# The rows of s and t by way of bfloat16 parts, and new queues for the first two tiles, in a fused graph attention and expert kernel

### What is the reference?

```python
inp = layernorm(x)                      # x: 1354 x 256
h = inp @ W
Wh1, Wh2 = h @ a[:256], h @ a[256:]     # the kernel's s and t, one number a node each
e = leaky_relu(Wh1 + Wh2.T, 0.2)        # 1354 x 1354
mask = adj > 0
p  =  softmax(where(mask,  e, -1e12), axis=1)
pn = -softmax(where(mask, -e, -1e12), axis=1)
x = x + elu(concat([p @ inp, pn @ inp], 1) @ wtrans)

flat = layernorm(layernorm(x)) * ln_scale + ln_bias
out_shared = swiglu(flat @ shared_in.T) @ shared_out.T + shared_b
# gates: the best of 2 groups, in it the top 2 of 4 experts, their softmax weights in comb
h_expert = swiglu(flat @ expert_in.T)   # one hidden layer for all 8 experts
x = x + out_shared + cnt @ expert_b + sum(comb[:, e] * (h_expert @ expert_out[e].T) for e in range(8))
```

### Which lines change?

The row of t (times 0.2) and the row of s are no longer made by 36 products of 128 x 128 with up to 512 columns (st_row). The columns of both are split on VectorE into three bfloat16 parts each, transposed into six rows, copied by ScalarE, and spread over the partitions by a product with a 6 x 128 matrix of zeros and ones (pick) that sums three of the rows: three products for t, three for s. The largest scores of tile 0 are read straight from PSUM (t_ps) rather than from t_row, and the second half of tile 0's mask goes from ScalarE to GpSimd. The columns come ahead of the first maxima. The products by wt_hi of two tiles of v run before the low part of weight 0 is needed. The order of the queues of all five engines through tiles 0 and 1, and of the weights' transfers, is new; shifts(2, 0), shifts(2, 1) and attend(2, 0) come ahead of flat_transposes(1). Filler products: after the sixth transpose of the input 1 instead of 4, and 6 more, 3 among the column products and 3 ahead of the transposes of the parts. Normalisation constants are made in four groups instead of five. The banks of PSUM of these stages move accordingly. Tiles 3 to 10 are as before.

The diff, cut to the queues and the new functions:

```diff
-        BY_POOL = [2, 3, 5, 10, 12]
+        BY_POOL = [5, 3, 2, 10, 12]
...
+                    sp.dma_start(m[T_PART:SHIFT, :], part_rows[0:3, :]).then_inc(t_rows_in, 16)
+
+            def load_x_rows():
...
+            load_weight(4)
+            load_weight(3)
+            load_part_rows()
+            load_x_rows()
+            load_weight(7)
+            load_adj(2)
+            load_weight(2)
             load_weight(6)
+            load_weight(11)
+            load_weight(10)
             load_weight(8)
-            sp.wait_ge(t_rows_done, 1)
-            sp.wait_ge(prep_chain, 2)
-            for m in madj:
-                sp.dma_start(m[T_PART:SHIFT, :], t_rows[:, :]).then_inc(t_rows_in, 16)
-            sp.wait_ge(inp_ready, BY_ACT_ROWS)
-            sp.wait_ge(inp_scaled, T - BY_ACT_ROWS)
-            for a, b in ROW_PARTS:
-                sp.dma_start(xall[a:b, 0:T - 1, :], x[0:(T - 1) * R, :].rearrange("(t p) c -> p t c", p=R)[a:b]).then_inc(x_rows, 16)
-            for a, b in LAST_PARTS:
-                sp.dma_start(xall[a:b, T - 1, :], x[(T - 1) * R + a:(T - 1) * R + b, :]).then_inc(x_rows, 16)
+            load_weight(12)
             load_weight(9)
...
-            weight_split(2)
+            pool.wait_ge(tcols, 3)
+            pool.wait_ge(madj_sign, 1)
+            nc.gpsimd.tensor_scalar(madj[0][0:R, 0:N], madj[0][0:R, 0:N], BIG, -BIG, ALU.mult, ALU.add).then_inc(first_mask, 1)
+            weight_split(5)
             pool.wait_ge(inp_tr, T)
             pool.wait_ge(wa_ready, 1)
             nc.gpsimd.memset(p_hi.rearrange("p u s (j i) -> p (u s j) i", i=P)[:, :, R:P], 1.0)
             nc.gpsimd.memset(p_lo.rearrange("p u s (j i) -> p (u s j) i", i=P)[:, :, R:P], 0.0).then_inc(pads, 1)
             pool.wait_ge(mcol_ready, 1)
             weight_split(3)
-            weight_split(5)
             lows(0, 0)
+            pool.wait_ge(mcol_ready, 2)
             lows(0, 1)
             lows(0, 2)
+            weight_split(2)
             lows(1, 0)
             rstd(0)
-            pool.wait_ge(y_ready, 1)
             lows(1, 1)
             flat_low(0)
+            weight_low(10)
+            hid_low(0, 0)
             lows(1, 2)
-            hid_low(0, 0)
-            weight_low(10)
             hid_low(0, 1)
-            pool.wait_ge(mcol_ready, 3)
             weight_low(12)
...
 
+            act.wait_ge(inp_h, T)
             row_sums(0, 1, 0)
-            act.wait_ge(s_mm, 1)
-            nc.scalar.activation(s_row[:, 0:512], s_ps, ACT.Copy, scale=1.0 / (X_SCALE * W_SCALE)).then_inc(rows_done, 1)
+            weight_hi(0)
+            mask(0)
+            act.wait_ge(part_rows_tr, 1)
+            nc.scalar.activation(part_rows[:, :], part_rows_ps[0:6, 0:NP], ACT.Copy).then_inc(part_rows_done, 1)
+            bias_high()
+            weight_hi(1)
             act.wait_ge(inp_l, T)
             row_sums(1, 1, 1)
             v_high(0)
+            act.wait_ge(s_mm, 1)
+            nc.scalar.activation(s_row[:, 0:512], s_ps, ACT.Copy).then_inc(rows_done, 1)
             v_high(1)
-            act.wait_ge(tcols, 2)
-            act.wait_ge(rows_done, 2)
+            v_high(2)
+            act.wait_ge(tcols, 3)
+            act.wait_ge(rows_done, 1)
             ramps(0, 0, 4)
-            v_high(2)
-            act.wait_ge(t_rows_tr, 1)
-            nc.scalar.activation(t_rows[:, :], t_rows_ps[0:3, 0:NP], ACT.Copy).then_inc(t_rows_done, 1)
-            ramps(0, 4, 8)
+            mrow_copy(0)
+            act.wait_ge(prep_chain, 2)
+            nc.scalar.activation(t_row[:, 0:N], t_ps[:, 0:N], ACT.Copy).then_inc(rows_done, 1)
             v_high(3)
-            mrow_copy(0)
-            v_high(4)
             mask(1)
             exps(0, 0)
+            ramps(0, 4, 8)
             highs(0, 0)
+            v_high(4)
+            ramps(0, 8, T)
             v_high(5)
             v_high(6)
-            ramps(0, 8, T)
             exps(0, 1)
             highs(0, 1)
+            weight_hi(4)
             v_high(7)
-            v_high(8)
-            weight_hi(1)
+            mrow_copy(1)
             exps(0, 2)
             highs(0, 2)
+            v_high(8)
+            ramps(1, 0, 4)
             v_high(9)
             v_high(10)
-            ramps(1, 0, 4)
-            mrow_copy(1)
             ramps(1, 4, 8)
             exps(1, 0)
             highs(1, 0)
-            ramps(1, 8, T)
-            weight_hi(4)
+            mask(2)
             elu_part(0)
+            weight_hi(6)
             exps(1, 1)
             highs(1, 1)
-            weight_hi(6)
-            bias_high()
+            ramps(1, 8, T)
+            weight_hi(7)
+            weight_hi(8)
+            act.wait_ge(ln_scaled, 1)
+            flat_scale(0)
             rest_of_s()
-            act.wait_ge(ln_scaled, 1)
-            first_tile()
-            for t in range(2, T - 1):
+            flat_high(0)
+            exps(1, 2)
+            weight_scaled(10)
+            route_exp(0)
+            tanhs(0, 0)
+            weight_hi(9)
+            highs(1, 2)
+            hid_high(0, 0)
+            cnt_copy(0)
+            tanhs(0, 1)
+            ramps(2, 0, T)
+            hid_high(0, 1)
+            weight_scaled(12)
+            mrow_copy(2)
+            weight_hi(11)
+            elu_part(1)
+            weight_hi(13)
...
@@ -885,17 +926,18 @@
                 nc.vector.scalar_tensor_tensor(out=st_col[:, :, :], in0=st_cols_ps[:, :, :, 0], scalar=1.0 / (X_SCALE * W_SCALE),
                                                in1=st_col[:, :, :], op0=ALU.mult, op1=ALU.add).then_inc(tcols, 1)
                 dve.wait_ge(tcols, 1)
+
+                r, q = rest[:, 0, :, :], rest[:, 1, :, :]
+                nc.vector.tensor_scalar(r[:, :, 0], st_col[:, :, 1], SLOPE, None, ALU.mult)
+                link(nc.vector.tensor_copy(r[:, :, 1], st_col[:, :, 0]))
+                link(nc.vector.tensor_copy(row_parts[:, :, :, 0], r))
+                link(nc.vector.tensor_tensor(q, r, row_parts[:, :, :, 0], ALU.subtract))
+                link(nc.vector.tensor_copy(row_parts[:, :, :, 1], q))
+                nc.vector.tensor_tensor(row_parts[:, :, :, 2], q, row_parts[:, :, :, 1], ALU.subtract).then_inc(tcols, 1)
                 nc.vector.scalar_tensor_tensor(out=t_ramp[:, :], in0=st_col[:, :, 1], scalar=1.0 - SLOPE, in1=t_pad[:, :],
                                                op0=ALU.mult, op1=ALU.add).then_inc(tcols, 1)
                 nc.vector.tensor_scalar(slope_s[:, :], st_col[:, :, 0], -SLOPE, None, ALU.mult)
 
-                r, q = t_rest[:, 0, :], t_rest[:, 1, :]
-                link(nc.vector.tensor_scalar(r, st_col[:, :, 1], SLOPE, None, ALU.mult))
-                link(nc.vector.tensor_copy(t_parts[:, :, 0], r))
-                link(nc.vector.tensor_tensor(q, r, t_parts[:, :, 0], ALU.subtract))
-                link(nc.vector.tensor_copy(t_parts[:, :, 1], q))
-                nc.vector.tensor_tensor(t_parts[:, :, 2], q, t_parts[:, :, 1], ALU.subtract).then_inc(tcols, 1)
-
             prep = Chain(dve, prep_chain, PREP_STEPS)
 
...
-                dve.wait_ge(madj_ready, t + 1)
+                if t == 0:
+                    dve.wait_ge(first_mask, 1)
+                else:
+                    dve.wait_ge(madj_ready, t)
 
             top, neg_bottom = stat[:, 8:9], stat[:, 9:10]
 
             def prepare_max(t, s):
 
                 hold()
-                prep.link(nc.vector.tensor_tensor_reduce(out=ttr_out[:, :], in0=madj[t % 2][:, 0:N], in1=t_row[:, 0:N], scale=1.0,
+                slope_t = t_ps if t == 0 else t_row
+                prep.link(nc.vector.tensor_tensor_reduce(out=ttr_out[0:R, :], in0=madj[t % 2][0:R, 0:N], in1=slope_t[0:R, 0:N], scale=1.0,
                                                          scalar=-2 * BIG, op0=(ALU.add, ALU.subtract)[s], op1=ALU.max,
-                                                         accum_out=(top, neg_bottom)[s]))
+                                                         accum_out=(top, neg_bottom)[s][0:R, :]))
...
+            columns()
+            weight_lo(0)
+            row_sums(1, 0)
             prepare_start(0)
-            dve.wait_ge(rows_done, 1)
+            dve.wait_ge(t_mm, 1)
             prepare_max(0, 0)
-            columns()
             prepare_max(0, 1)
+            v_low(0)
             prepare_shift(0)
-            for j in range(3):
-                v_low(j)
-            row_sums(1, 0)
+            weight_lo(1)
+            v_low(1)
             scores(0, 0)
+            row_sums(0, 0)
+            v_low(2)
             v_low(3)
+            prepare_start(1)
+            dve.wait_ge(rows_done, 2)
+            prepare_max(1, 0)
+            prepare_max(1, 1)
+            prepare_shift(1)
             scores(0, 1)
-            for j in range(4, 7):
-                v_low(j)
+            v_low(4)
+            v_low(5)
+            bias_low()
             mean()
-            prepare_start(1)
-            prepare_max(1, 0)
```

(234 more changed lines are left out.)

141 lines of the change are left out of this document (54 added, 87 removed).

### What did one profiled run look like?

How to read it: one execution, slowest core, us unless ns; L and a number is a source line. 1 busy time by engine, 2 the same in 40 slices (tenths; PEclk the granted TensorE clock), 3 DMA queues, 4 the chain that set the end, 5 groups by cost and what they waited for, 6 DMA issues and landing times.

```text
span 348.4 us, 7648 instructions
## 1 busy us (share of the span) xinstructions
PE 332.6 (95%) x2935; PEld 233.7 (67%) x2936; DVE 281.2 (81%) x731; ACT 209.2 (60%) x394; POOL 144.7 (42%) x143
## 2 busy tenths in 40 slices
PE   8899969967899999999999999999999999999996
PEld 3564556942596696696696696696696696696663
DVE  6787987999889689689689689689689689685474
ACT  3889967878495395395395395395395395361130
POOL 6757614462254264264264264264264264261120
PEclk9999998988999999999999999999999999999999
DMA  8992930412030030030030030030030000000000
GB/s 255 317 253 82 231 116 2 122 60 77 3 94 0 2 95 1 2 94 0 2 94 1 2 95 0 3 92 2 0 87 3 0 16 2 0 18 3 12 4 13
DMA packets 10392, 19.64 MB, mean 56 GB/s; under 512 B 2100, under 2 KB 7460, under 8 KB 10356
## 3 DMA queue, kind: packets, MB, share of 16 engines
q1 hardware_dynamic: 10356, 19.15, 19.6%
HBM read 17.75 MB, written 1.39 MB: 55 GB/s over the span
## 4 chain that ended last, share of the span: by engine, by line
PE 80%; DVE 10%; ACT 4%; issue 3%; DMA 1%; POOL 1%; SPq 0%; DVEq 0%; POOLq 0%
PE psum L1338 15%; PE psum L1374 10%; PE psum L1378 10%; PE psum L1375 10%; PE psum L1302 7%; PE psum L1298 7%; PE psum L1297 7%; PE psum L1285 3%; DVE ew L832 2%; PE psum L1231 1%; DMA xall<-x 1%; PE psum L1355 1%; PE psum L1359 1%; PE psum L1356 1%; PE psum L1316 1%
## 5 line engine op out<-in xcount | busy, mean ns | idle before, releaser
L539 POOL TENSOR_TENSOR work<-work 128x992 f16<-128x992 f32 (+3 forms) x33 | 70.9, 2149 | 43.4 <-ACT work L666 42.9
L1375 PE MATMUL psum<-ew,h_hi 128*128 128x512 f16 x164 | 62.1, 379 | 0.0
L1374 PE MATMUL psum<-ew,h_hi 128*128 128x512 f16 x164 | 62.1, 379 | 0.0
L1338 PE MATMUL psum<-flat_hi,in_hi 128*128 128x124 f16 (+1 forms) x352 | 57.9, 217 | 0.3 <-POOL flat_lo L543 0.3
L1338 PE MATMUL psum<-flat_hi,in_lo 128*128 128x124 f16 (+1 forms) x352 | 57.9, 217 | 0.0
L1338 PE MATMUL psum<-flat_lo,in_hi 128*128 128x124 f16 (+1 forms) x352 | 57.9, 217 | 0.0
L1297 PE MATMUL psum<-v_hi,work 128*128 128x257 f16 x242 | 55.3, 275 | 0.2 <-ACT work L666 0.2
L1298 PE MATMUL psum<-v_lo,work 128*128 128x256 f16 x242 | 55.4, 275 | 0.0
L548 POOL TENSOR_TENSOR h_lo<-hid,h_hi 128x496 f16<-128x496 f32 (+1 forms) x22 | 30.7, 1394 | 37.0 <-ACT h_hi L695 37.0
L1058 DVE SCALAR_TENSOR_TENSOR acc_o<-psum,comb,acc_o 128x256 f32<-128x256 f32 x43 | 20.8, 484 | 28.8 <-PE psum L1378 28.1
L1378 PE MATMUL psum<-ew,h_lo 128*128 128x512 f16 x164 | 42.1, 379 | 0.0
(11 more groups left out here) (196 smaller groups left out, 669.4 us busy)
## 6 DMA issues: line engine op xcount, KB each, us to landing
adj_sb<-adj SPq DMA_DIRECT2D x11, 592.4 KB
stage<-ex_out SPq DMA_DIRECT2D x8, 512.0 KB, 5.2
out<-acc_o SPq DMA_DIRECT2D x11, 112.0 KB
xall<-x SPq DMA_DIRECT2D x1, 1120.0 KB
xall<-x SPq DMA_DIRECT2D x2, 512.0 KB, 5.4
stage<-sh_in SPq DMA_DIRECT2D x2, 512.0 KB, 10.0
stage<-ex_in SPq DMA_DIRECT2D x2, 512.0 KB, 11.7
adj_sb<-adj SPq DMA_DIRECT2D x10, 63.5 KB
```

Source lines behind the costliest of these rows:

```text
L539: nc.gpsimd.tensor_tensor(scored(p_lo[:, u], t, u), scored(prob[:, u % 2], t, u), scored(p_hi[:, u], t, u), ALU.subtract).then_inc(plo_don ...
L1338: ins = mm(bank[:, c * P:c * P + rows(t)], lhsT=a[:, w, k, cols], rhs=b[:, k, 0:rows(t)], start=(n == 0), stop=(n == len(terms) - 1))
L1374: mm(bank, lhsT=h_hi[:, 1, k, :], rhs=ew[:, 0, k, cols], start=(k == 0), stop=False)
L1375: mm(bank, lhsT=h_hi[:, 1, k, :], rhs=ew[:, 1, k, cols], start=False, stop=False)
```

### How long did it take before?

| what | before |
|---|---|
| median time of 3 runs | 349.98 us |
| time of the profiled execution | 350.11 us |
| its span in the trace | 348.4 us |
| TensorE (PE) busy | 332.6 us, 95% |
| VectorE (DVE) busy | 281.2 us, 81% |
| ScalarE (ACT) busy | 209.2 us, 60% |
| GpSimd (POOL) busy | 144.7 us, 42% |
| chain that ended last | PE 80%, DVE 10%, ACT 4%, issue 3% |

### Did it help?

Change in run time: +2.2%.

The changed kernel takes 357.12 us (median of 4 runs, 355.77 to 359.55) against 349.56 us for the kernel before on the same chip (348.02 to 351.61): a ratio of 1.0216, 95% interval 1.0184 to 1.0247. It is 7.6 us slower. The profiled execution took 357.17 us, with a span of 355.4 us against 348.4.

What follows compares the result with a forecast made beforehand. TensorE, full from 120 to 320 us, was taken as the bound, with VectorE nearly full before about 91 us. Gains of 6 us from the queues and 2 us at the head took 350.0 to 342 us, range 335 to 349.

Steps and rivals of the forecast that it cites:

- The stretch from 120 to 320 us does not change: From 120 to 320 us: TensorE is busy for all 200 us at the full granted clock, and the change leaves that alone.
- The time can change only ahead of about 91 us, where TensorE is not full: Before about 91 us: TensorE has idle time and lost clock; VectorE's 11.7 idle us cap the gain unless its work moves later.
- TensorE gets 5.3 us less to do: Products for rows s and t: removing 36 saves some 7.1 us; six short ones add 1.2 us, three fillers 0.6 us.
- The head gains 1 to 2 us: First tile's head: little gain, 1 to 2 us, since the row of t needs new steps before the maxima start.
- The strongest other side: in-order engines wait on each other, 354 us: Queues, first shift and late weights: waits cost what the order wins plus 4 us; slower by over 1% given 0.09.
- The queues win back 6 us of TensorE's idle time and lost clock: Reordered queues of the early tiles: about a third to a half of 14.8 us of idle and lost clock, 6 us.
- The five low-part splits: VectorE's chain before: five splits in a row (2.36 and 5.07 us) while TensorE waits; tile 2's work would stand among them.

### Why was the prediction wrong?

The forecast was 342 us, with a range of 335 to 349 us; the kernel took 357.12 us, slower and not faster. The main cause of the measured outcome: in the new order of the queues, short VectorE steps on SBUF fall beside long GpSimd subtractions on SBUF and stand still until these end, and TensorE waits for VectorE (8.6 us from 60 to 120 us, against 5.1 us in the kernel before). With GpSimd's subtractions of these tiles replaced by memsets in both kernels (low parts left out) the changed kernel was 1.4 us slower (343.83 against 342.47 us) and not 7.6 us (357.12 against 349.56).

- *The stretch from 120 to 320 us does not change.* Right: TensorE is busy for all of it in both.
- *The time can change only ahead of about 91 us, where TensorE is not full.* This failed. TensorE had been full from 91 to 120 us (29.0 of 29 us busy), but the change could empty it: it is busy for 25.7 us there, at a mean clock of 0.94, and 4.8 of the 7.1 us are lost between y of tile 1 (the normalised attention result that the expert layers start from) and the scores of tile 3. With zeros for the low parts in both kernels that stretch differs by 0.9 us.
- *TensorE gets 5.3 us less to do.* Mis-sized: its busy time up to the scores of tile 3 falls by 2.5 us (104.85 to 102.36), though more of it is at the lower clock. It bought no time, since TensorE's idle time up to there grew from 13.1 to 22.5 us.
- *The head gains 1 to 2 us.* Right in direction: the first scores begin at 30.68 us and not at 33.18, 2.5 us earlier, although the first maxima begin 2.7 us later (24.31 against 21.66 us). It is not safe, though: with tile 0's tail put first again, and with zeros for the low parts, the profiled execution of the new order had a granted clock of 0.70 and 0.68 from 20 to 30 us, and the first scores began at 33.0 and 33.3 us.
- *The strongest other side: in-order engines wait on each other, 354 us.* The sign of this case came true, its mechanism only in part: VectorE idles 2.7 us more up to the scores of tile 3, but putting attend(2, 0) back behind the hidden product took out a 2.4 us wait and still gave 356.18 us, since waits of 0.8 and 1.9 us opened ahead of it.
- *The queues win back 6 us of TensorE's idle time and lost clock.* This is the step that failed: TensorE's idle time up to the scores of tile 3 grew by 9.5 us, and its mean clock fell from 0.96 to 0.95. The step counted VectorE's 69.3 busy us (of the 81 us from 10 to 91 us) as fixed work, so that a new order could only fill gaps. In the trace before, 10.6 us up to 118 us were already steps held beside GpSimd (a 128 x 2 step of 1.58 us, with 0.22 us its usual time), and the order decides how many and which. The five low-part splits that the forecast took for plain work showed it: the first two took 2.36 us, 1.18 us each, and the next three 5.07 us, 1.69 us each; nor do they run in a row, as other VectorE steps stand between the two and the three. In the changed kernel the held time is 14.9 us, and VectorE is busy 4.3 us longer for nearly the same steps.
- *What was not seen in the diff.* The change takes out a GpSimd wait, the one for y of tile 0 ahead of lows(1, 1). It looks like a wait that only delays. In the kernel before it let VectorE make y in 0.41 us; without it the subtraction begins 0.06 us ahead of that step, which takes 2.15 us. TensorE then stands for 4.2 us and goes on at the lower granted clock (attend(1, 1) in 4.9 instead of 2.8 us). With that one wait put back alone the kernel took 353.43 us, 3.7 us less. At y of tile 1 that run was 2.0 us ahead; the other 1.7 us are granted clock from 100 to 120 us, behind a wait of the same length, and nothing in the edit is shown to cause them.

What stays open: why the granted clock falls behind a wait in one execution and not in another; how much of the gain with memsets is GpSimd being done sooner; how the 1.4 us that remain without the subtractions split between later waits and the clock, and whether tile 0's tail placed first brings anything by itself; that run ranged from 352.32 to 357.10 us.

### What carries over to other kernels?

Before reordering queues where VectorE is nearly full, compare each VectorE line's longest duration with its middle one: a step of five or ten times its usual time beside a GpSimd subtraction is time that depends on the order, and a new order can lose it as well as win it. A GpSimd wait ahead of a long SBUF step may be there to let a short VectorE step on the path go first; delaying GpSimd by 0.4 us brought y forward by 1.9 us here. A short GpSimd step can be held beside a long VectorE split too (1.48 us for its usual 0.55), so look at both engines. Let long GpSimd steps start beside VectorE steps that read PSUM, which kept their length. And compare the granted clocks before ranking small edits: executions of one kernel lay up to 5 us apart here, the fastest ones at the highest mean clock.

### What did the runs show of the hardware?

- GpSimd's low parts cost far more than its own time suggests: replacing them by memsets in tiles 0 to 2 made the kernel before 8.2 us faster (350.71 to 342.47 us), though its chain of waits gave GpSimd 1%. Part of that is clock (a mean of 0.98 for 0.96 up to the scores of tile 3). A held VectorE step is booked as VectorE's.
- A step that reads a single SBUF tensor (L1023, beside two numbers a partition) was held too, for 2.15 us; beside a 0.92 us memset it took 0.98 us, so a GpSimd step that only writes held it as well.
- The granted clock fell behind some single waits of TensorE and not behind others: after 4.2 us of idle the next products took 0.42 us each against 0.27, while behind a wait of 2.4 us for the counts of tile 1 it fell in the changed kernel (0.89 from 110 to 120 us) and not with the GpSimd wait put back (1.00).
- The holding goes both ways: a GpSimd step on 128 numbers (0.55 us in most tiles) took 1.48 us beside a VectorE split that had begun 0.16 us earlier.
- The changed kernel's four runs ranged over 3.8 us, and their mean clocks from 0.970 to 0.986; the slowest run had the lowest clock.
